# Scaling one token tile of u on VectorE instead of ScalarE in a selective-scan layer

### Which function is being tuned?

```python
def step(h, inp):
    xt, dtt, Bt, Ct = inp
    dA = jnp.exp(dtt[:, :, None] * A[None])
    h = h * dA + (dtt * xt)[:, :, None] * Bt[:, None, :]   # 16 states per channel
    y = jnp.einsum('bds,bs->bd', h, Ct)
    return (h, y)
```

### Which lines change?

For states 5, 7, 9, 11, 13 and 15 ScalarE scales three of the four token tiles of u, and VectorE scales the last, between the two scans of the state two before. TensorE waits for both.

```diff
+V_SCALED = (5, 7, 9, 11, 13, 15)
...
                 pe.wait_ge(u_scaled_ready, n + 1)
+                if s in V_SCALED:
+                    pe.wait_ge(u_last_scaled, V_SCALED.index(s) + 1)
...
-                for tile in range(TT):
+                for tile in range(TT - (s in V_SCALED)):
                     last = fn(u_scaled[:, n % 2, tile], u_tokens[:, tile], ACT.Copy, scale=b_tokens[:, tile, s:s + 1])
...
+            def scale_last_u(s):
+
+                n = turn_drives(s)
+                vec.wait_ge(u_kept, NH)
+                vec.wait_ge(b_kept, 1)
+                vec.wait_ge(drive_turned, NH * (n - 1))
+                V.tensor_scalar(u_scaled[:, n % 2, TT - 1], u_tokens[:, TT - 1], b_tokens[:, TT - 1, s:s + 1], None,
+                                ALU.mult).then_inc(u_last_scaled, 1)
...
             for s in range(NS):
-                for half in range(NH):
-                    scan_step(s, half)
+                scan_step(s, 0)
+                if s + TURN_EARLY in V_SCALED: scale_last_u(s + TURN_EARLY)
+                scan_step(s, 1)
```

More of the change, by code:

```diff
@@ L388, in mamba_ffn_program @@
         u_scaled_ready = sem("u_scaled_ready")
+        u_last_scaled = sem("u_last_scaled")
         drive_turned = sem("drive_turned")
```

### Where does the old version spend its time?

The page is one execution under the profiler, slowest core; times in us unless marked ns, Lnnn a source line. Parts: engine busy times, 40 slices in busy tenths (PEclk is TensorE's granted clock), DMA queues, the critical chain, the costliest instruction groups (busy, mean ns, idle before and its releaser), DMA issues.

```text
span 195.7 us, 1967 instructions; the slowest of 8 cores (194.6 to 195.7 us)
## 1 busy us (share of the span) xinstructions
PE 146.5 (75%) x502; PEld 66.9 (34%) x504; DVE 168.7 (86%) x294; ACT 138.5 (71%) x220; POOL 153.0 (78%) x127
## 2 busy tenths in 40 slices
PE   7999988693422399955244269599999999898991
PEld 2433333120000043311000044456664564644571
DVE  0496989979999899999999899999888988689953
ACT  2145698899997566799979362899999993045341
POOL 2392659999999999959999993779897997292364
PEclk9999999999655558999755555879999999999998
DMA  5850000000000000000060000225546441000001
GB/s 124 303 175 0 0 0 3 2 2 0 0 0 0 2 0 0 2 0 0 7 160 1 0 0 0 50 72 90 103 86 101 92 100 13 0 0 2 3 0 54
DMA packets 4891, 7.56 MB, mean 39 GB/s; under 512 B 512, under 2 KB 2048, under 8 KB 4880
## 3 DMA queue, kind: packets, MB, share of 16 engines
q1 hardware_dynamic: 4592, 7.16, 15.5%
q10 hardware_dynamic: 288, 0.27, 0.5%
HBM read 7.14 MB, written 0.29 MB: 38 GB/s over the span
## 4 chain that ended last, share of the span: by engine, by line
PE 45%; POOL 17%; ACT 15%; DVE 13%; issue 8%; POOLq 0%; DVEq 0%
PE kd_banks L706 15%; POOL weight L1391 11%; ACT weight L894 7%; PE row_banks L549 5%; POOL weight L1386 4%; PE row_banks L671 4%; PE kd_banks L480 4%; PE kd_banks L671 3%; DVE weight L1167 3%; PE row_banks L573 2%; PE kd_banks L549 2%; DVE kd_banks L1153 2%; PE kd_banks L699 2%; ACT L815 1%; ACT weight L949 1%
## 5 line engine op out<-in xcount | busy, mean ns | idle before, releaser
L894 ACT ACTIVATE weight<-lag,a_neg 128x512 f32<-128x512 f32 (+1 forms) x64 | 54.6, 925 | 8.5 <-DVE weight L1167 6.7
L1391 POOL TENSOR_TENSOR weight<-weight,u 128x1024 f32<-128x1024 f32 x22 | 51.0, 2348 | 2.4 <-ACT weight L894 2.4
L1167 DVE SCALAR_TENSOR_TENSOR weight<-weight,row_banks 128x512 f32<-128x512 f32 (+1 forms) x54 | 46.2, 900 | 1.8 <-POOL weight L1391 1.2
L1399 POOL TENSOR_TENSOR dt<-lag,xc 128x512 f32<-128x512 f32 x31 | 38.7, 1274 | 8.6 <-DVE lag L1202 6.5
L573 PE MATMUL row_banks<-bc_parts,pick_row 96*128 96x512 bf16 x48 | 20.5, 502 | 31.7 <-DVE weight L1167 30.5
L706 PE MATMUL kd_banks<-dt,packed 128*128 128x512 f32 x64 | 30.6, 609 | 0.0
L1202 DVE TENSOR_TENSOR_SCAN lag<-weight,h,kd_banks 128x512 f32<-128x512 f32 x18 | 22.1, 1267 | 2.5 <-POOL dt L1399 2.2
L1386 POOL TENSOR_TENSOR weight<-weight,u 128x1024 f32<-128x1024 f32 x9 | 21.1, 2352 | 2.2 <-ACT weight L894 2.1
L970 ACT ACTIVATE u_scaled<-u_tokens,b_tokens 128x256 f32<-128x256 f32 x52 | 22.0, 493 | 0.0
L573 PEld LDWEIGHTS row_banks<-bc_parts,pick_row 96*128 96x128 bf16 x48 | 3.6, 105 | 53.4 <-DVE weight L1167 42.9
L949 ACT ACTIVATE weight<-dt,a_neg 128x512 f32<-128x512 f32 x32 | 21.0, 709 | 0.0
(11 more groups left out here) (161 smaller groups left out, 256.9 us busy)
## 6 DMA issues: line engine op xcount, KB each, us to landing
xc<-c_stage SPq DMA_DIRECT2D x16, 256.0 KB, 4.8
gate<-in_w_ffn SPq DMA_DIRECT2D x1, 560.0 KB, 7.5
taps_bc<-in_taps SPq DMA_DIRECT2D x2, 256.0 KB, 6.5
pre_t<-in_x_pre SPq DMA_DIRECT2D x1, 512.0 KB, 8.6
pre_t<-in_x_pre SPq DMA_DIRECT2D x1, 257.5 KB, 3.5
seg_t<-in_x_seg SPq DMA_DIRECT2D x1, 257.5 KB, 7.8
x_res<-in_x_rows SPq DMA_DIRECT2D x1, 256.0 KB, 8.0
out<-out_rows SPq DMA_DIRECT2D x4, 64.0 KB, 1.6
```

Of the source, the lines that this page charges most:

```text
L894: fn(weight_at(c, s, half), lag[:, half, tokens(c)], ACT.Exp, scale=a_neg[:, half, s:s + 1]).then_inc(w_ready, 1)
L1167: V.scalar_tensor_tensor(w, w, 1.0, by, ALU.mult, ALU.mult, accum_out=acc[:, c, half, s:s + 1]).then_inc(acc_done, 1)
L1391: G.tensor_tensor(w, w, u[:, half, tokens(c)], ALU.mult).then_inc(z_weighted, 1)
L1399: G.tensor_tensor(prod_at(s, half), h_at(s, half), c_row_at(s), ALU.mult).then_inc(prod_ready, 1)
```

### How fast was the old version?

| what | before |
|---|---|
| time, median of 3 | 198.67 us |
| profiled execution, span | 195.7 us |
| VectorE busy | 168.7 us (86%) |
| GpSimd busy | 153.0 us (78%) |
| TensorE busy | 146.5 us (75%) |
| ScalarE busy | 138.5 us (71%) |
| VectorE scans of the own tokens, L1202 | 32 of about 1.27 us, idle before them 2.5 + 1.5 us |
| GpSimd products, L1399 | 31, mean 1274 ns |
| VectorE gating from PSUM, 128x256, L1216 | mean 416 ns |
| own-token stage | about 118 to 167 us |

### Did it help?

Change in run time: -0.48%.

With the change the kernel takes 197.64 us (median of 16 runs, 196.38 to 198.63) against 198.69 us (16 runs, 198.18 to 199.38). The ratio is 0.9952, with an interval of 0.9935 to 0.9970: about 1 us faster, just inside half a per cent. The ratios of this document are taken over fast runs: one run of a later kernel, at 207.68 us with two cores at a lower granted clock, is left out of its median.

What follows compares the result with a forecast made beforehand. The prediction took TensorE's chain, waiting about 1.0 us for ScalarE, to set the end, with TensorE then the limit. 198.67 - 1.0, and a little back for clashes with GpSimd, gave 197.8 us, range 196.9 to 200.0 us.

Steps and rivals of the forecast that it cites:

- About 1.0 us is TensorE waiting for ScalarE, and the whole of it comes off.: From 145.68 to 160.60 us TensorE spends 14.92 us where 13.88 would do; about 1.0 us of waiting comes off.
- ScalarE time saved before 146 us buys nothing, as TensorE's chain has no gap there.: Earlier in the state loop TensorE runs without a gap, so ScalarE time saved there was claimed to gain nothing.
- VectorE's six scalings cost 0.4 us each, 2.5 us in all, and fit into 4.0 us of idle time.: VectorE's added scalings, estimated from a 416 ns PSUM operation, were to fit its idle before the scans, with less slack.
- TensorE is then the limit.: In the state loop, once ScalarE's 1.0 us of waiting is gone, TensorE's 2.60 us a state allows no more gain.
- The way to the other side: Rival: VectorE's six scalings each wait a whole 1.27 us GpSimd product, 10.0 us against 4.0 idle; unlikely for all six.
- The reason given against it: GpSimd starts its product only after the scan that VectorE's scaling follows, so whole-product waits for all six were held unlikely.

### Why the time fell by 1 us and not by 2.5

The main cause is ScalarE's relief. It was relieved of 6 x 0.42 = 2.5 us, but TensorE, whose work ends the stage, had waited for it only about 1.05 us, and no more than that could come off. With ScalarE's six scalings left out and none on VectorE in their place, the kernel took 197.19 us against 198.51 us for the kernel before, run beside it on the same chip (ratio 0.9938, 0.9916 to 0.9961); with VectorE's six scalings added and ScalarE left as it was, 198.86 us (ratio 1.0029, 1.0006 to 1.0051). The two together give the measured 197.64 us against 198.69 us (0.9952). The length on TensorE from the first turned drive to the last add ("the stretch"), 41.86 us before, changed by -1.3, +0.2 and -1.1 us in these three.

Point by point, as the prediction had it:

- "About 1.0 us is TensorE waiting for ScalarE, and the whole of it comes off." Right: the last five states and a turn took 14.92 us before and 13.86 us after, 1.06 us less, and the stretch shrank by the same amount on the profiled core. The forecast was 197.8 us, the measured time 197.64 us. That it came so near is in part luck, as the next two points show.
- "ScalarE time saved before 146 us buys nothing, as TensorE's chain has no gap there." Wrong. With VectorE scaling for the early states 5, 7 and 9 alone the kernel took 197.67 us against 198.51 us (ratio 0.9967, 0.9949 to 0.9985), and the stretch fell to 40.67 us, as with all six. ScalarE never waits in this loop (before the change it is busy for all 30 us from 130 to 160 us on the profiled core), so time saved early stays as a lead and is used up later, where TensorE had waited: 3 x 0.42 = 1.26 us of lead against 1.05 us of waiting. The chain of waits shows who was late at each moment, not from when the lateness was made. The late states 11, 13 and 15 alone, which by this step should have brought it all, gave 198.09 us (ratio 0.9986, 0.9963 to 1.0009) and 0.64 us on the stretch: one of their three savings comes after the last scan that the end depends on. So the early half of the change carries all of its effect on the stretch.
- "VectorE's six scalings cost 0.4 us each, 2.5 us in all, and fit into 4.0 us of idle time." The term was too small. On the profiled core they took 0.55 to 0.61 us each, 3.5 us in all, and no idle time is left before its scans (0.0 us, from 4.0). It still fitted, barely, with VectorE at 5.23 us for two states beside TensorE's 5.20. Without a product in its way one scaling takes 0.33 us, less than the estimate; the rest is waiting for the tail of a GpSimd product. On core 4, where all six took 0.33 us, the stretch was 40.81 us against 40.80 us, so on the profiled core the longer time cost nothing. The estimate came from an operation on PSUM of the same size, 416 ns, which is another kind of operation.
- "TensorE is then the limit." Half right. With a quarter of TensorE's turning left out for the six states on top of the change, 1.3 us of work, the kernel took 197.27 us and the stretch on TensorE fell by 0.2 us only; with VectorE's scalings gone as well it took 196.36 us (ratio 0.9889, 0.9874 to 0.9904) and the stretch fell by another 0.9 us. VectorE stands right behind TensorE. The times cannot say which costs the last tenths in the changed kernel, as leaving out either part alone moved them by less than the intervals, but the traces can. On six cores, those where TensorE's first turned drive already ran at the higher clock, the waits for VectorE's scans behind the scalings cost 0.3 to 0.5 us, by comparison with cores of the same start in the kernel without them (39.87 to 40.07 us against 39.56 to 39.57 us, the waits at the start taken off). On the other two TensorE was the limit alone. Why a core starts one way or the other stays open.
- The way to the other side, that each scaling waits for a whole GpSimd product of 1.27 us and the kernel ends near 203.5 us (its own terms, 197.67 + 6.0, give 203.7), did not come. The clash is real, but its cost was 0.27 us each, since the product in the way had begun 0.8 us before the scaling did. The trace shows it: the product ends at 138.04 us, the scaling that began at 137.58 us ends at 138.18 us, and the next product is 0.05 us longer than the one before. The reason given against it, that GpSimd starts its product only after the scan that the scaling follows, was wrong: the product in the way belonged to the scan before that one. What decides is when the scaling falls: with a quarter of TensorE's turning left out, two scalings on one core took 1.05 and 1.32 us, nearly a whole product, and the stretch on that core was 41.77 us where the median was 40.55. The Trainium skill, on the page "SBUF — State Buffer", in the section "Who interferes with whom", says that a `tensor_scalar` of VectorE in a 2-port mode and a GpSimd operation exclude each other for a whole instruction, whoever starts first; this trace agrees that one blocks the other, with 0.60 us against 0.33 us when GpSimd was idle; no run here shows the mode.

The profiled execution's span grew from 195.7 to 196.5 us although the kernel is faster. That core began its first VectorE work 1.46 us later and the stretch 1.99 us later; read within the stretch it is 1.06 us faster, and the others 0.9 to 1.3 us.

### What carries over to other kernels?

When an engine that never waits is relieved, the saving is a lead that lasts: place it early, in front of the stretch where the others wait for it, and stop when it covers that waiting (here three operations did the work of six on the stretch). Before giving work to an engine with idle time, compare all engines over the same two or three steps: a relief brings only the distance to the next one, and here two stood at 5.20 and 5.23 us behind 5.66. Read a stage as a length on each core, from one named operation to another, when the span of the slowest core carries a late start from elsewhere.

### What was not expected of the hardware?

- The same VectorE tensor-scalar, 128x256 f32 from SBUF to SBUF, took 0.33 us with GpSimd idle and up to 1.32 us with a GpSimd product running. In all 130 cases of these traces where it took over 0.34 us, it ended 0.15 to 0.16 us after that product: its cost is what the product has still to run, and not the whole of it. GpSimd paid 0.05 us: 1.33 us instead of 1.28.
- Whether the two meet depends on when the scaling falls, and that changed with the loop: with ScalarE unrelieved and pacing it at 2.83 us a state, most of VectorE's scalings took 0.33 us (32 of the 48 on all cores), while in the faster loop of the changed kernel 42 of the 48 on all cores ran into a product and the six of core 4 did not. A cost measured in the old loop need not hold in the new one.
